# A fused graph-network kernel: the first two dense layers of each block of the last layer as three one-pass products of rounded and remaining parts

## What was changed

The first and second dense layer of a block are no longer one fp32 product each. ACT copies the block's sum, rounded, to `agg_hi`; DVE subtracts that from the sum in PSUM and writes `agg_lo`, behind its chunk 1; PE makes three one-pass products. For the second layer ACT rounds `hidden_hi` and DVE writes `hidden_lo`, both behind chunk 4. The second and third layer move to PE's slots behind chunks 3 and 5, and the stages of ACT and DVE lie behind chunks 1, 3, 4, 6 and 7. The four weights are split once, earlier in the kernel. The third layer stays fp32.

```diff
-ACT_STAGES, DVE_STAGES = {1: 0, 3: 1, 5: 2, 7: 3}, {3: 0, 5: 1, 7: 2}
+ACT_STAGES = {1: 0, 3: 1, 4: 2, 6: 3, 7: 4}
+DVE_STAGES = {1: 0, 3: 1, 4: 2, 6: 3, 7: 4}
...
+                def three(o, i, hi, lo):
+                    w_of = w_hi[:, 2 * (r % 2) + i, :]
+                    mm(o, w_of, hi, stop=False)
+                    mm(o, w_of, lo, start=False, stop=False)
+                    mm(o, w_lo[k][:, i, :], hi, start=False).then_inc(mm_done, 1)
                 def first(b):
-                    pe.wait_ge(agg_copied, b + (MLP0 * BLOCKS + n + 1))
-                    mm(e[0][:, :], weight(k), aggT[:, :]).then_inc(mm_done, 1)
+                    pe.wait_ge(w_split, 2)
+                    pe.wait_ge(dve_part, 2 * b + (BLOCKS + 2 * n + 1))
+                    three(e[0][:, :], 0, agg_hi[:, :], agg_lo[:, :])
                 def second(b):
-                    pe.wait_ge(dve_part, 2 * b + (BLOCKS + 2 * n + 1))
-                    mm(e[1][:, :], weight(k + 1), t[0][:, :]).then_inc(mm_done, 1)
+                    pe.wait_ge(dve_part, 2 * b + (BLOCKS + 2 * n + 2))
+                    three(e[1][:, :], 1, hidden_hi[:, :], hidden_lo[:, :])
                 def third(b):
-                    pe.wait_ge(dve_part, 2 * b + (BLOCKS + 2 * n + 2))
+                    pe.wait_ge(second_made, b + (n + 1))
...
-                return {0: first, 2: second, 4: third}
+                return {0: first, 3: second, 5: third}
...  (ACT, mlp)
-                    nc.scalar.activation(aggT[:, :], acc[:, b % 2, :],
+                    nc.scalar.activation(agg_hi[:, :], acc[:, b % 2, :],
                                          ACT.Copy).then_inc(agg_copied, 1)
-                    temps_free(p, b)
...
+                elif stage == 2:
+                    act.wait_ge(hidden_made, b + (r * BLOCKS + 1))
+                    nc.scalar.activation(hidden_hi[:, :], t[0][:, :],
+                                         ACT.Copy).then_inc(hidden_rounded, 1)
...  (DVE, mlp)
-                if stage < 2:
-                    dve.wait_ge(hidden_lin, 2 * b + (2 * r * BLOCKS + stage + 1))
-                    leaky(t[stage][:, :], t[2 + stage][:, :]).then_inc(dve_part, 1)
+                if stage == 0:
+                    dve.wait_ge(agg_copied, b + (p * BLOCKS + 1))
+                    tt(agg_lo[:, :], acc[:, b % 2, :], agg_hi[:, :].bitcast(FP32),
+                       ALU.subtract).then_inc(dve_part, 1)
+                    return
+                if stage in (1, 3):
+                    k = stage // 2
+                    dve.wait_ge(hidden_lin, 2 * b + (2 * r * BLOCKS + k + 1))
+                    leaky(t[k][:, :], t[2 + k][:, :])                        .then_inc((hidden_made, second_made)[k], 1)
+                    return
+                if stage == 2:
+                    dve.wait_ge(hidden_rounded, b + (r * BLOCKS + 1))
+                    tt(hidden_lo[:, :], t[0][:, :], hidden_hi[:, :].bitcast(FP32),
+                       ALU.subtract).then_inc(dve_part, 1)
                     return
```

More of the change, by code:

```diff
@@ L188, in build @@
         result = x_gru
-        w = sb("w", W_ALL, P)
+        w, w_at = sb_at("w", W_ALL, P)
+        w_hi = over("w_hi", w_at, 4, P)
+        w_lo = {k: over(f"w_lo{k}", w_at + 4 * P * k, 2, P) for k in (W_UV, W_VU)}
         cols = sb("cols", C_ALL)
@@ L206, in build @@
         t = [pair[:, i, :] for pair in (t01, t23, t45) for i in range(2)]
+        agg_hi, agg_lo = over("agg_hi", agg_at, BW), over("agg_lo", agg_at + 4 * BW, BW)
+        hidden_hi, hidden_lo = over("hidden_hi", t45_at, BW), over("hidden_lo", t45_at + 4 * BW, BW)
         adj_hi += [over("adj_hi8", t23_at, HALF_QT, BW), over("adj_hi9", t45_at, HALF_QT, BW)]
@@ L276, in build @@
         hidden_lin = sem("hidden_lin")
+        hidden_made, hidden_rounded = sem("hidden_made"), sem("hidden_rounded")
+        second_made = sem("second_made")
+        w_rounded, w_split = sem("w_rounded"), sem("w_split")
         score_ready = sem("score_ready")
@@ L621, in aggregated @@
                 act.wait_ge(adj_used, (b + p * BLOCKS) * CHUNKS + CHUNKS)
[L623 to L628, removed]
             def small(n, func):
@@ L814, in mlp @@
                 p = MLP0 + r
+                c = (C_UV, C_VU)[r % 2]
                 if stage == 0:
                     aggregated(p, b)
-                    nc.scalar.activation(aggT[:, :], acc[:, b % 2, :],
+                    nc.scalar.activation(agg_hi[:, :], acc[:, b % 2, :],
                                          ACT.Copy).then_inc(agg_copied, 1)
-                    temps_free(p, b)
-                elif stage < 3:
-                    k = stage - 1
+                elif stage in (1, 3):
+                    k = stage // 2
                     act.wait_ge(mm_done, mm_before(p, b) + (k + 1))
-                    c = (C_UV, C_VU)[r % 2] + k
                     nc.scalar.activation(t[2 + k][:, :], e[k][:, :], ACT.Identity,
-                                         bias=cols[:, c:c + 1]).then_inc(hidden_lin, 1)
+                                         bias=cols[:, c + k:c + k + 1]).then_inc(hidden_lin, 1)
+                elif stage == 2:
+                    act.wait_ge(hidden_made, b + (r * BLOCKS + 1))
+                    nc.scalar.activation(hidden_hi[:, :], t[0][:, :],
+                                         ACT.Copy).then_inc(hidden_rounded, 1)
                 elif p == PASSES - 1:
@@ L866, in _ @@
             log_pair(BLOCKS)
+            for i, k in enumerate((W_UV, W_VU)):
+                nc.scalar.activation(w_hi[:, 2 * i:2 * i + 2, :], w[:, k:k + 2, :],
+                                     ACT.Copy).then_inc(w_rounded, 1)
             act.wait_ge(adj_used, BLOCKS * CHUNKS)
@@ L908, in _ @@
                         round_hi(p, b, stages(r, b - 1))
-            for stage in range(4):
+            for stage in range(5):
                 mlp(ROUNDS - 1, BLOCKS - 1, stage)
@@ L1379, in _ @@
             lift_end(BLOCKS - 1)
+            for i, k in enumerate((W_UV, W_VU)):
+                dve.wait_ge(w_rounded, i + 1)
+                tt(w_lo[k][:, :, :], w[:, k:k + 2, :], w_hi[:, 2 * i:2 * i + 2, :].bitcast(FP32),
+                   ALU.subtract).then_inc(w_split, 1)
             for m, c in enumerate(split_chunks(HYPER)):
@@ L1419, in _ @@
             steps.restart()
-            for stage in range(3):
+            for stage in range(5):
                 mlp(ROUNDS - 1, BLOCKS - 1, stage)
```

## The computation

```python
def _mlp(x, W1, b1, W2, b2, W3, b3):
    a = jax.nn.leaky_relu
    x = a(x @ W1 + b1, NEG_SLOPE)
    x = a(x @ W2 + b2, NEG_SLOPE)
    return a(x @ W3 + b3, NEG_SLOPE)
u, v = (u_node_feats, v_node_feats)      # u: x of the layers before
for _ in range(NUM_ROUNDS):              # 3
    v = _mlp(uv_adj_mat @ u, uv_W1, ...) # both matrices are adj
    u = _mlp(vu_adj_mat @ v, vu_W1, ...)
return v                                 # so five products adj @ . are needed
```

## Where the time went without the edit

| | before |
|---|---|
| time, median of 3 runs (lowest to highest) | 1952.45 us (1950.24 to 1952.76) |
| profiled execution: its time, its span | 1947.85 us, 1946.1 us |
| PE busy | 1847.8 us (95%) |
| DVE busy | 1617.4 us (83%) |
| ACT busy | 1361.4 us (70%) |
| mean granted TensorE clock | 0.981 |
| chain that ended last | PE 73%, DVE 16%, issue 7%, ACT 3% |

### One profiled run, no edit

How to read it: one execution, slowest core, us unless ns; L and a number is a source line. 1 busy time by engine, 2 the same in 40 slices (tenths; PEclk the granted TensorE clock), 3 DMA queues, 4 the chain that set the end, 5 groups by cost and what they waited for, 6 DMA issues and landing times.

```text
span 1946.1 us, 28535 instructions
## 1 busy us (share of the span) xinstructions
PE 1847.8 (95%) x9320; PEld 1461.8 (75%) x9320; DVE 1617.4 (83%) x2590; ACT 1361.4 (70%) x1631; POOL 0.8 (0%) x7
## 2 busy tenths in 40 slices
PE   7999999899939999999999999999999999999997
PEld 3665564577629999999888888888888888888875
DVE  1665664888869999999698898888888888889997
ACT  1655664777649899998677777777777777777774
POOL 0000000000000000000000000000000000000000
PEclk9999999999969999999999999999999999999999
DMA  9766665688824555555699999999999999999993
GB/s 396 293 246 216 216 230 202 238 308 300 302 106 140 204 177 188 181 192 186 239 343 342 341 345 345 343 345 344 341 345 341 343 342 343 341 345 346 353 351 116
DMA packets 75802, 545.39 MB, mean 280 GB/s; under 512 B 8544, under 2 KB 8544, under 8 KB 9824
## 3 DMA queue, kind: packets, MB, share of 16 engines
q1 hardware_dynamic: 75744, 544.58, 76.5%
HBM read 542.45 MB, written 2.10 MB: 280 GB/s over the span
## 4 chain that ended last, share of the span: by engine, by line
PE 73%; DVE 16%; issue 7%; ACT 3%; DMA 1%; DVEq 0%; SPq 0%; ACTq 0%
PE acc L368 61%; PE epi L368 11%; DVE ring L936 6%; DVE adj_lo L936 2%; DVE ring L1245 2%; DVE t L942 1%; DVE work L939 1%; DMA ring<-in_adj 1%; PE epi L549 1%; ACT t L671 0%; ACT adj_hi L840 0%; DVE stats L956 0%; DVE stats L1083 0%; DVE lifted L939 0%; ACT t L653 0%
## 5 line engine op out<-in xcount | busy, mean ns | idle before, releaser
L936 DVE TENSOR_TENSOR adj_lo<-ring,adj_hi 128x1024 fp32r<-128x1024 f32 x780 | 902.7, 1219 | 152.6 <-ACT adj_hi L840 148.6
L840 ACT ACTIVATE adj_hi<-ring 128x1024 fp32r<-128x1024 f32 x780 | 771.6, 1050 | 103.7 <-PE acc L368 93.3
L368 PE MATMUL acc<-adj_hi,value_hi 128*128 128x512 f32 x1280 | 534.5, 418 | 4.5 <-DVE adj_lo L936 4.5
L368 PE MATMUL acc<-adj_hi,value_lo 128*128 128x512 f32 x1280 | 501.0, 391 | 0.0
L368 PE MATMUL acc<-adj_lo,value_hi 128*128 128x512 f32 x1280 | 499.8, 390 | 0.0
L368 PEld LDWEIGHTS acc<-adj_hi,value_hi 128*128 128x128 f32 x1280 | 240.9, 188 | 71.4 <-DVE adj_lo L936 15.4
L368 PEld LDWEIGHTS acc<-adj_lo,value_hi 128*128 128x128 f32 x1280 | 240.9, 188 | 66.4 <-issue 18.7
L368 PEld LDWEIGHTS acc<-adj_hi,value_lo 128*128 128x128 f32 x1280 | 240.5, 188 | 51.4
L775 ACT ACTIVATE ring<-ring,minus_max 128x2048 f32<-128x2048 f32 x64 | 128.4, 2006 | 36.0 <-DVE minus_max L1245 36.0
L936 DVE TENSOR_TENSOR ring<-ring,xT 128x2560 f32<-128x2560 f32 x64 | 146.3, 2287 | 7.0 <-ACT work L785 6.2
L549 PE MATMUL epi<-ident,ring 128*128 128x128 f32 x1024 | 131.8, 275 | 15.1 <-ACT ring L775 15.1
(11 more groups left out here) (180 smaller groups left out, 2004.0 us busy)
## 6 DMA issues: line engine op xcount, KB each, us to landing
ring<-in_adj SPq DMA_DIRECT2D x448, 1024.0 KB, 4.8
ring<-in_adj_rows SPq DMA_DIRECT2D x64, 1024.0 KB, 5.1
xT<-in_x_feats SPq DMA_DIRECT2D x1, 2048.0 KB, 25.7
out<-x_gru SPq DMA_DIRECT2D x8, 256.0 KB, 5.3
x_in<-in_x_nodes SPq DMA_DIRECT2D x1, 1792.0 KB, 10.5
w<-in_weights SPq DMA_DIRECT2D x1, 1024.0 KB, 13.0
brow<-in_rows SPq DMA_DIRECT2D x1, 320.0 KB, 14.2
x_in<-in_x_nodes SPq DMA_DIRECT2D x1, 256.0 KB, 3.2
```

Source lines behind the costliest of these rows:

```text
L368: return nc.tensor.matmul(o, lhsT, rhs, start=start, stop=stop)
L840: nc.scalar.activation(adj_hi[hi_buffer(p, c, h)][:, :, :], ring[:, c, part, :], ACT.Copy).then_inc(hi_ready, 1)
L936: return v.tensor_tensor(o, a, b, op)
```

## Measured

Run time stayed within half a per cent, up by 0.43%.

| | before | after |
|---|---|---|
| time, median of 6 runs each | 1951.03 us (1948.1 to 1952.76) | 1958.72 us (1956.94 to 1962.45) |
| after / before | | 1.0043, 95% interval 1.0029 to 1.0056 |
| profiled execution: its time, its span | 1947.85 us, 1946.1 us | 1961.32 us, 1959.4 us |
| PE busy | 1847.8 us | 1845.3 us |
| DVE busy | 1617.4 us | 1667.2 us |

The kernel is slower, as forecast, by 0.43%, some 8 us. The two profiled executions lie 13.3 us apart, because that of before was 3 us under the median of its kernel and that of after 3 us over it.

What follows compares the result with a forecast made beforehand. TensorE, never idle in the last layer, would wait on VectorE's longer path to the first layer: rounds one to four even, fifth round +13 us, tail +2, weight splitting +0.5 at most; stated sum +14, forecast 1965 us, range 1944 to 1977.

Steps and rivals of the forecast that it cites:

- the fifth round: Last layer's fifth round: end of block about 1.9 us longer, 11.4 or more against 9.1; block about 26.7, +2.1, six blocks +13.
- What TensorE saves: Dense layers of a last-layer block: two layers at 0.68 us instead of some 0.94 save about 0.5 us a block.
- Rounds one to four: Last layer's first four rounds: a TensorE stall of some 0.4 us and 0.2 for loading weights make them come out even.
- The loop that was forecast: Third layer's start through VectorE's end of block, chunks 0 and 1, to next first layer: 9.5 us against TensorE's 9.1.
- The stall of 0.4 us and the 0.2 for loading weights: TensorE before a block's first layer, first four rounds: waits some 0.4 us for its operand, 0.2 more to load weights.
- VectorE's price of a subtraction: Two more 128x512 subtractions a block on VectorE, about 0.65 us each.
- The tail: End of the kernel: two subtractions and a rounding in series, about +2 us.
- The strongest way to the other side: First layer's operand in time in four rounds: 16 us saved outweighs fifth round's +4 and tail, about 1943 us; faster 0.22.
- its own terms, 13, 2 and 0.5 at most: Whole kernel: fifth round's six blocks +13 us, the tail about +2, splitting the weights +0.5 at most.

## Review

### Why the prediction was right: the fifth round had no room on VectorE

The forecast was 1965 us, slower, with a range from 1944 to 1977; 1958.72 us was measured against 1951.03. The main cause of the loss is the one that it named, the fifth round: a block there took 26.98 us instead of 24.77, 13.3 us over six blocks, because VectorE got two more subtractions there and began the end of each block later. With the change taken out of the fifth round alone, the kernel took 1943.54 us against 1948.66 for the kernel before beside it.

Point by point:

- **What TensorE saves: forecast 0.5 us a block, in fact 0.35.** The step that was mis-sized is the price of an fp32 layer, put at 0.94 us as a third of all that was not a one-pass product. The chain of waits of the kernel before shows it directly (start, duration, what):

```profile
1811.13 0.86 PE epi L368 x2
1811.99 5.48 PE acc L368 x24
1817.47 0.86 PE epi L368 x2
```

  In the chain after, the three products of a second layer take 0.69 us:

```profile
1874.50 0.69 PE epi L378 x3
1875.20 5.47 PE acc L378 x24
```

  Two layers save 2 x 0.17 us. With the layers in their old slots, where nothing of VectorE stood in the way, a block of rounds one to four fell from 24.50 to 24.14 us, all of that saving. The Trainium skill, "FP8 and Floating Point Precision", section "TensorE Precision Notes", counts four passes for true fp32; four one-pass products at 0.228 us each (5.48/24) would be 0.91 us, an estimate, and the trace has 0.86.

- **Rounds one to four: forecast even, in fact 0.16 us a block faster, 5 us.** The loop that was forecast is there: third layer, end of the block, chunks 0 and 1, `agg_lo`, next first layer. From the third layer's start to VectorE's first step, however, 1.35 us were put in, read from a timeline in which VectorE came straight from chunk 7 without idle time; that was its own queue. Where it does wait for the third layer, the timeline after has 1.09 us:

```profile
1504.78 1.05 PE L378 MATMUL epi<-w,t 128*128 128x128 f32 x8
1505.87 0.69 DVE L953 TENSOR_TENSOR t<-epi,brow 128x512 f32<-128x512 f32 x1 [0.87 <-PE epi L378]
1508.61 4.63 DVE L953 TENSOR_TENSOR adj_lo<-ring,adj_hi 128x1024 fp32r<-128x1024 f32 x4
1513.15 0.69 DVE L953 TENSOR_TENSOR agg_lo<-acc,agg_hi 128x512 fp32r<-128x512 f32 x1
1513.75 4.62 DVE L953 TENSOR_TENSOR adj_lo<-ring,adj_hi 128x1024 fp32r<-128x1024 f32 x4
1513.98 0.47 PE L378 MATMUL epi<-agg_hi,w_hi 128*128 128x512 f32 x1
```

  9.2 us from the third layer to the next first one, against the 9.5 forecast and the 9.1 that TensorE needs for its own work. The stall of 0.4 us and the 0.2 for loading weights came to 0.2 together: with its wait, the first layer takes 0.89 us in the chain after, where the change in the old slots has 0.69. So the loop keeps 0.2 of the 0.35 us and lets 0.16 through. The 24.6 us a block from which the forecast started were 24.50 as well.

- **VectorE's price of a subtraction: right.** 0.65 us was forecast; `agg_lo` above is followed 0.60 us later by the next subtraction. The Trainium skill, "VectorE: DVE Perf Modes", section "The TRN2 errata", gives (N + 151)/0.96 ns for an fp32 addition of two tensors; for 512 elements that is 0.69 us, an estimate, and the records of these subtractions have 0.68 to 0.69.

- **The fifth round: forecast +2.1 us a block, measured +2.2.** The loop that was forecast binds, through VectorE's end of the block. Kernel after:

```profile
1853.52 1.06 PE L378 MATMUL epi<-w,t 128*128 128x128 f32 x8
1854.61 0.69 DVE L953 TENSOR_TENSOR t<-epi,brow 128x512 f32<-128x512 f32 x1 [0.89 <-PE epi L378]
1860.04 4.63 DVE L953 TENSOR_TENSOR adj_lo<-ring,adj_hi 128x1024 fp32r<-128x1024 f32 x4
1864.58 0.69 DVE L953 TENSOR_TENSOR agg_lo<-acc,agg_hi 128x512 fp32r<-128x512 f32 x1
1865.32 0.50 PE L378 MATMUL epi<-agg_hi,w_hi 128*128 128x512 f32 x1 [0.99 <-DVE agg_lo L953]
```

  From the third layer to the next first one it takes 11.8 us; 11.4 or more was forecast. That this came so near is in part luck, for two terms of it were mis-sized in opposite ways: VectorE begins after 1.09 us and not 1.35, and its end of the block is 2.7 us longer than in rounds one to four (5.43 against 2.74) and not 1.9. The 1.9 was a difference of busy times, in which the gaps between VectorE's steps do not count.

  One thing was not seen: before the change, it was already VectorE that needed most there. It took 24.77 us a block without a wait for TensorE, while TensorE needed 24.51 (1799.31 to 1823.82 us, from one third layer to the next in the chain). Two third layers in that chain and VectorE's step behind the second:

```profile
1823.82 0.89 PE epi L368 x8
1922.12 0.89 PE epi L368 x8
```

```profile
1924.47 0.68 DVE L936 TENSOR_TENSOR t<-epi,brow 128x512 f32<-128x512 f32 x1
```

  VectorE's end of a block began 0.68 us after the third layer had ended at 1824.71 us, and 1.46 us after it at 1923.01 us: it fell behind, and the round was over before this cost TensorE more than 0.3 us. So VectorE's own pace, put at 25.2 us a block with the added work (its busy 23.9 and 1.3), was in fact 25.98, the figure of the whole change in the old slots, where VectorE waits for no third layer. Adding two idle subtractions to the kernel before, its order untouched, cost the fifth round 1.2 us a block (25.98) and rounds one to four nothing (24.50); moving the layers later without a new instruction cost it 1.3 us (26.05) and rounds one to four nothing that counts (24.53). The change does both.

- **The tail: forecast +2 us, in the two profiled executions 3.5** (from the last copy of a sum out of PSUM to the end, 14.8 and 18.3 us). The added rounding and two subtractions in series are 2.1 of it; the rest is TensorE at a lower clock, below. The low clock does not need the change: three executions with fp32 layers in the last block, where it fell as well, took 15.6 to 15.8 us, which leaves about 2.6 us to the change.

- **The strongest way to the other side** was that rounds one to four keep the whole saving, for 1943 us. Part of it happened: 24.34 instead of 24.50, a third of the 0.5 us assumed. But the fifth round at VectorE's own pace, put at +4 us in that sum, would have cost 7.3 (25.98 against 24.77, six times).

- **The measured loss is 6 us under the forecast.** The forecast said +14 us (its own terms, 13, 2 and 0.5 at most, make 15), the medians say +8. About 5 of the gap are the gain of rounds one to four. What is left cannot be placed: the stages of the two traces add up to -5.3 + 13.3 + 3.5 = +11.5 us, 4 more than the medians differ by, the first copy of a sum in the last layer lies between 973.0 and 978.4 us in the six traces, in layers that the change hardly touches, and each kernel has one trace.

### What to carry to other kernels

A trade of TensorE time for VectorE time is priced stage by stage: the same change gained 0.16 us a block in the rounds where VectorE had 2.6 us of room and lost 2.2 in the round where it had none, and a mean share of busy time shows neither. Where engines work in program order, the place of a step can weigh as much as its work: moving two layers one chunk later cost 1.3 us a block of the fifth round without a new instruction. A delay read from a row where the engine came straight from other work is that engine's queue, not the latency of what it follows; and a difference of busy times leaves out the gaps, here 1.9 us for an end of a block that took 2.7 longer.

### What the runs showed of the hardware beyond that

In the last, serial block TensorE's granted clock fell in the execution of the kernel after and held in that of the kernel before. Busy times of the kernel before, then after (after the share of each engine: granted clock, DMA share, GB/s):

```profile
1931.00:1935.00 4.00, 1.81 (x4) 0.59 (x4) 0.69 (x1) 1.28 (x2) 0.00 (x0) 1.00 0.14 52
1935.00:1938.40 3.40, 1.82 (x10) 0.97 (x8) 0.73 (x2) 0.69 (x1) 0.00 (x0) 1.00 0.00 0
```

```profile
1941.00:1945.00 4.00, 1.00 (x4) 0.49 (x3) 1.51 (x3) 1.29 (x3) 0.00 (x0) 1.00 0.17 66
1945.00:1949.00 4.00, 1.65 (x3) 0.83 (x3) 0.89 (x2) 1.31 (x2) 0.00 (x0) 0.53 0.00 0
1949.00:1952.00 3.00, 2.08 (x8) 1.78 (x8) 0.83 (x2) 0.00 (x0) 0.00 (x0) 0.50 0.00 0
```

After 1945 us the clock is near 0.5, its lower level of 1.2 GHz; before, it stayed at 2.4. The second layer's products then took 1.66 us in the chain and the third layer 2.09, where the first layer's had taken 0.95 and the third layer of before 1.17. The added steps are not needed for it. With two idle subtractions added to the kernel before, the last block has the layers of before, and TensorE worked the same 1.81 us in its first 4, but the third layer ran at 0.50:

```profile
1935.40:1939.40 4.00, 1.81 (x5) 0.59 (x4) 0.69 (x1) 1.28 (x2) 0.00 (x0) 1.00 0.17 66
1941.40:1943.50 2.10, 2.05 (x8) 1.76 (x8) 0.01 (x1) 0.00 (x0) 0.00 (x0) 0.50 0.00 0
```

In the other two executions with fp32 layers in the last block the third layer was slow too: in these three VectorE waited 2.0 to 2.2 us for it where the kernel before had 1.25. Of the six traces only that of the kernel before kept the higher clock through the third layer; what decides it, no run here shows.
